# An attention and routed-expert block: last sum on VectorE, hits in bfloat16, products of zeros in three standstills

### What is the reference?

```python
h = _layernorm(x, axis=-1) * (1 + ca) + sa
x = x + ga * _L0_attn_ref(h, wave_w, wave_b, kernel_w, kernel_b, out_w)
h = _layernorm(x, axis=-1) * (1 + cb) + sb
x = x + gb * _L0_ffn_ref(h, router_w, router_b, expert_w, expert_b)
...
# in _L0_ffn_ref
_, top_k_indices = jax.lax.top_k(routing_weights, 2)
mask = jax.nn.one_hot(top_k_indices, 8).sum(axis=-2)
out = einsum('bse,ehd,bsd->bsh', mask, expert_w, h) + einsum('bse,eh->bsh', mask, expert_b)
```

### What was edited?

The sum with `x` goes to VectorE for all units, in iteration `i` for unit `i-2`, at the end of VectorE's list; ScalarE's copy and TensorE's product with `x` are gone, and stores and the next biases wait for VectorE. `hit` and the identity that it is multiplied with are bfloat16; ScalarE makes that identity once. The zero products are 5 for 2 ahead of the first unit, 18 for 9 in iteration -1, and new ones stand in iteration 0 (38), 1 (18) and 2 (12).

```diff
-        hit = sb("hit", [P, BT, 2, NP * E]);
+        hit = sb("hit", [P, BT, 2, NP * E], BF16); ident16 = sb("ident16", [P, P], BF16);
...
             def store(n):
-                if n < LATE - 1:
-                    sp.wait_ge(a_out, n + 1)
-                else:
-                    sp.wait_ge(v_out, n - LATE + 2)
+                sp.wait_ge(v_out, n + 1)
...
-            def total(n):
-                act.wait_ge(t_out, n + 1)
-                nc.scalar.activation(of_x(n), moe_bank(n)[:, 0:tiles(n) * C].rearrange("p (a c) -> p a c", c=C),
-                                     ACT.Copy).then_inc(a_out, 1)
...
                 if i == -1:
                     clear(3)
+                    act.wait_ge(d_first, 16)
+                    nc.scalar.activation(ident16[:, :], ident, ACT.Copy).then_inc(a_id, 1)
...
-                run(i, -2, total)
                 run(i, 2, norm1)
...
                 second(i, 0, set_ends, 1)
+                run(i, -2, total)
...
-            warm_up(2)
+            warm_up(5)
             pe.wait_ge(d_first, 16)
...
             def back_mk(n):
                 pe.wait_ge(v_hit, n + 1)
+                if n == 0:
+                    pe.wait_ge(a_id, 1)
...
-                        ins = mm(pL[0:NP * E, bt * P:(bt + 1) * P], hit[:, bt, k, :], ident,
+                        ins = mm(pL[0:NP * E, bt * P:(bt + 1) * P], hit[:, bt, k, :], ident16[:, :],
...
                     elif n == LAST:
-                        pe.wait_ge(v_out, 1)
+                        pe.wait_ge(v_out, LATE)
                     elif n > 0:
-                        pe.wait_ge(a_out, n)
+                        pe.wait_ge(v_out, n)
...
             def back_out(n):
                 pe.wait_ge(a_moe, before(n + 1))
                 for bt in range(tiles(n)):
-                    dst = moe_bank(n)[:, bt * P:(bt + 1) * P]
-                    if n < LATE - 1:
-
-                        pe.wait_ge(v_x2, n + 1)
-                        mm(dst, ident, of_x(n)[:, bt, :], start=True, stop=False)
-                        ins = mm(dst, moeT[:, bt * P:(bt + 1) * P], ident, start=False, stop=True)
-                    else:
-                        ins = nc.tensor.transpose(dst, moeT[:, bt * P:(bt + 1) * P], ident)
+                    ins = nc.tensor.transpose(moe_bank(n)[:, bt * P:(bt + 1) * P], moeT[:, bt * P:(bt + 1) * P], ident)
...
                 if i == -1:
-                    warm_up(9)
+                    warm_up(18)
                 run(i, -2, back_experts, 0)
                 second(i, -2, back_experts, 1)
+
+                if i == 1:
+                    warm_up(18)
+                elif i == 2:
+                    warm_up(12, pT[0])
                 run(i, -1, back_x2T)
                 if i > 0:
                     warm_up(4, pT[0])
                 run(i, -1, back_logits)
-                if i > 0:
+
+                if i == 0:
+                    warm_up(38)
+                elif i > 0:
                     warm_up(2, pT[0])
```

More of the change, by code:

```diff
@@ L173, in build @@
         d_out = sem("d_out")
-        g_zero = sem("g_zero"); a_zero = sem("a_zero"); v_zero = sem("v_zero")
+        g_zero = sem("g_zero"); a_zero = sem("a_zero"); a_id = sem("a_id"); v_zero = sem("v_zero")
         v_kbp = sem("v_kbp"); v_ebp = sem("v_ebp"); v_modT = sem("v_modT"); v_gate = sem("v_gate")
@@ L193, in build @@
         t_mk = sem("t_mk"); a_mk = sem("a_mk"); t_mb = sem("t_mb"); v_hm = sem("v_hm")
-        t_moe = sem("t_moe"); a_moe = sem("a_moe"); t_out = sem("t_out"); a_out = sem("a_out"); v_out = sem("v_out")
+        t_moe = sem("t_moe"); a_moe = sem("a_moe"); t_out = sem("t_out"); v_out = sem("v_out")
         block = ctx.enter_context(nc.Block())
@@ L907, in total @@
                 nc.vector.tensor_tensor(of_x(n), moe_bank(n)[:, 0:tiles(n) * C].rearrange("p (a c) -> p a c", c=C),
-                                        of_x(n), ALU.add).then_inc(v_out, 1)
+                                        of_x(n),
+                                        ALU.add).then_inc(v_out, 1)
             start()
```

### Where does the old version spend its time?

How to read it: one execution, slowest core, us unless ns; L and a number is a source line. 1 busy time by engine, 2 the same in 40 slices (tenths; PEclk the granted TensorE clock), 3 DMA queues, 4 the chain that set the end, 5 groups by cost and what they waited for, 6 DMA issues and landing times.

```text
span 308.4 us, 5553 instructions
## 1 busy us (share of the span) xinstructions
PE 270.5 (88%) x1919; PEld 196.6 (64%) x1926; DVE 267.3 (87%) x555; ACT 232.6 (75%) x646; POOL 64.1 (21%) x59
## 2 busy tenths in 40 slices
PE   6680983999499999999999999999999999899995
PEld 2430732784388567875797579848784778577664
DVE  7979987999969789999999999979999999783462
ACT  4775778799967998799879988898679756754301
POOL 3103401620443010800280016202530200010100
PEclk9965767799959999999999999999999999999999
DMA  5630000020000400050005000320023002300101
GB/s 170 216 85 1 2 0 0 0 71 2 0 2 9 148 1 2 1 173 0 1 2 173 0 0 2 95 81 1 2 58 115 1 1 64 109 2 0 36 0 51
DMA packets 12011, 12.93 MB, mean 42 GB/s; under 512 B 1021, under 2 KB 10960, under 8 KB 11216
## 3 DMA queue, kind: packets, MB, share of 16 engines
q1 hardware_dynamic: 11540, 12.19, 13.4%
q10 hardware_dynamic: 444, 0.40, 0.5%
HBM read 10.44 MB, written 2.15 MB: 41 GB/s over the span
## 4 chain that ended last, share of the span: by engine, by line
PE 50%; ACT 18%; DVE 16%; issue 8%; DMA 5%; POOL 1%; ACTq 0%; DVEq 0%; POOLq 0%
PE pE L1134 9%; PE pT L1051 7%; PE pR L1051 6%; DVE AT L834 5%; PE pL L1110 5%; PE pR L1028 4%; ACT A L499 4%; DMA mkb<-mask_rows 3%; ACT xn L399 3%; PE pY L1065 3%; PE pY L1134 3%; PE pL L1102 2%; ACT c L482 2%; DVE hm L901 2%; PE pT L985 2%
## 5 line engine op out<-in xcount | busy, mean ns | idle before, releaser
L798 DVE COPY_PREDICATED T<-mask,T 128x672 f32<-128x672 int16 (+11 forms) x54 | 83.1, 1539 | 0.5
L834 DVE TENSOR_TENSOR AT<-T,c 128x2064 f32<-128x2064 f32 x32 | 72.4, 2305 | 0.0
L499 ACT ACTIVATE A<-pT 128x512 f32<-128x512 f32 x64 | 34.9, 596 | 23.7 <-PE pT L1051 23.5
L1134 PE MATMUL pE<-hm,late 128*128 128x256 f32 x224 | 52.6, 386 | 0.0
L1134 PEld LDWEIGHTS pE<-hm,late 128*128 128x128 f32 x224 | 41.2, 190 | 6.6
L1051 PE MATMUL pT<-first,AT 128*128 128x128 f32 x256 | 36.4, 289 | 9.2 <-DVE AT L844 9.2
L315 POOL TENSOR_SCALAR ve<-sq 128x4 f32<-128x4 f32 (+1 forms) x14 | 8.3, 590 | 173.8 <-ACT xn L365 173.8
L321 POOL TENSOR_TENSOR rs<-ve,mhalf 128x4 f32<-128x4 f32 (+1 forms) x18 | 32.9, 1827 | 46.6 <-DVE ve L711 39.8
L1051 PEld LDWEIGHTS pT<-first,AT 128*128 128x128 f32 x256 | 31.2, 150 | 15.2 <-DVE AT L844 10.8
L499 ACT ACTIVATE A<-pR 128x512 f32<-128x512 f32 x64 | 35.2, 610 | 1.0 <-PE pR L1051 1.0
L901 DVE TENSOR_TENSOR hm<-mkb,h2T 128x2048 f32<-128x2048 bf16 x13 | 29.8, 2289 | 6.5 <-DMA mkb<-mask_rows 6.5
(11 more groups left out here) (149 smaller groups left out, 418.8 us busy)
## 6 DMA issues: line engine op xcount, KB each, us to landing
mkb<-mask_rows SPq DMA_DIRECT2D x6, 1024.0 KB, 5.3
x<-in_x SPq DMA_DIRECT2D x7, 256.0 KB, 5.9
out<-x SPq DMA_DIRECT2D x7, 256.0 KB, 5.7
late<-in_late SPq DMA_DIRECT2D x1, 592.0 KB, 3.9
mkb<-mask_rows SPq DMA_DIRECT2D x1, 512.0 KB, 3.8
x<-in_x SPq DMA_DIRECT2D x2, 128.0 KB, 3.5
wmod<-in_wmod ACTq DMA_DIRECT2D x1, 256.0 KB, 4.1
out<-x SPq DMA_DIRECT2D x2, 128.0 KB, 3.5
```

Source lines behind the costliest of these rows:

```text
L499: nc.scalar.activation(A[b][:, m, 2 * j:2 * j + 2, :].rearrange("p h l -> p (h l)"), four_banks(k)[:, :], ACT.Copy).then_inc(a_A, 1)
L798: nc.vector.copy_predicated(rows[:, :, :, j0:j1], spread(mask[:, k, 0:w, j0:j1], [P, w, H, j1 - j0], 2), rows[:, :, :, j0 + (1 << bit):j1 ...
L834: nc.vector.tensor_tensor(AT[:, bt, :, :].rearrange("p h (j r) -> p h j r", r=BLK), spread(T[n % 2][:, bt, 0:H, 0:NB], [P, H, NB, BLK], 3) ...
L1134: ins = mm(dst, weT[:, e, :], hm[b][:, e, :], start=False, stop=(e == E - 1))
```

### How fast was the old version?

| | before |
|---|---|
| median of 3 runs | 308.44 us (308.04 to 310.49) |
| the profiled execution's own time | 310.25 us |
| its span in the profile | 308.4 us |
| TensorE busy | 270.5 us (88%) |
| VectorE busy | 267.3 us (87%) |
| ScalarE busy | 232.6 us (75%) |
| granted TensorE clock, mean | 0.938 of full |
| granted clock, 12 to 25, 25 to 40, 40 to 55 us | 0.71, 0.68, 0.66 |
| granted clock, 55 to 70, 70 to 85, 85 to 100 us | 0.88, 1.00, 0.77 |
| granted clock, 100 to 280 us | 1.00 |
| hit products' share of the chain of waits (L1110) | 4.6% |
| VectorE busy in the last 36.8 us | 17.53 us |

### Faster or slower?

Change in run time: -3.7%.

| | before | after |
|---|---|---|
| median | 308.24 us (304.91 to 310.49, 4 runs) | 296.51 us (295.26 to 298.49, 4 runs) |
| ratio to before | | 0.963, 95% interval 0.958 to 0.969 |
| the profiled execution's own time | 310.25 us | 298.49 us |
| its span | 308.4 us | 296.7 us |
| mean granted TensorE clock in it | 0.938 | 0.982 |

The kernel became 3.7% faster, about twice the gain that was forecast. Page of the changed kernel: busy time by engine, the granted clock in 40 slices, and the chain that ended last.

The account below looks back on a forecast made before the run. TensorE's order of work and VectorE's sum share the 32.2 us steady limit. 308.4 - 1.5 (steady) - 1.5 (end) - 3 (clock) = 302.4 us, put at 302.8 us for small delays; range 299.0 to 306.5 us.

Parts of the forecast that it names:

- The clock in the first iterations: First three iterations: new zero products fit TensorE's standstills with the clock at its upper level, counted as 3 us.
- about 8 us of half-clock work: Before 94 us: half-clock work on the chain of waits adds up to roughly 8 us, 3 us of it counted.
- The steady iterations: Steady stage: VectorE, at 31.7 of 32.2 us with the sum, limits the gain; 0.3 us for each of five, 1.5 us.
- at most 0.5 us: Steady iteration: the most it can give, as VectorE with the added 0.69 us sum has 31.7 of 32.2 us.
- the 2.6 us that were forecast: TensorE per iteration: fewer products with x, plain transpose and shorter hit products take 2.6 us off its work.
- The end: Last 36.8 us: hit products lie on the chain of waits, so their full cut of about 1.5 us comes through.
- The other side: Clock falls before the 38 products, following transposes start 6 us late, time 312 us; slower by over 1% given 0.06.

### Why was the prediction wrong?

The forecast was 302.8 us with a range of 299.0 to 306.5 us; the kernel took 296.51 us. The direction was right and both causes were named, but three terms were too small. A stage is here the stretch between the starts of TensorE's transposes into the gate of two units that follow each other: stage 0 is the first 43.51 us of the kernel before, the stages 3 to 6 are its steady iterations of 32.2 us (32.4 us the last), the stages 7 and 8 and the part after them are its end.

**The clock in the first iterations: forecast 3 us, measured 6.9 us.** This is the step that failed by most. I had counted about 8 us of half-clock work on the chain of waits before 94 us and then took less than half of it, "as ScalarE and VectorE are busy too". Both numbers were too small. By the pieces of the chain the half clock cost some 11 us in the first three stages (an estimate: 4.4, 3.7 and 3.3 us), and with the zero products alone, where the kernel took 303.88 us beside 310.5 us, these stages were 6.9 us shorter in the trace: 3.8, 0.2 and 2.9 us. So a good half of the cost came back, most of it in the first and the third stage, and nearly nothing in the second. VectorE's load left room for it, though not everywhere: before the change it was idle for 5.3 us of the first 43.51 us (but only 0.2 us between 25 and 40 us), 3.2 us of the 30.27 us of the next stage and 5.0 us of the 34.70 us of the third. Why the second stage gave so little is not shown. With only the zero products up to iteration 0 (5, 18 and 38) stage 0 fell by 3.6 us, and with only those of iterations 1 and 2 (18 and 12) stage 2 fell by 2.9 us.

**The steady iterations: forecast 1.5 us, measured 3.9 us.** The forecast let each of five iterations gain 0.3 us, with VectorE's load at 31.7 us after taking on the sum. The direction of the argument held: VectorE is the new limit, busy 31.32 us of 31.56 us, and its share of the chain rose from 16% to 47%. But its load was 0.4 us less than I had added up. I had put the 0.69 us of the sum on the highest of three steady iterations of the kernel before (31.05, 30.84 and 29.84 us), and with the sum alone on VectorE the next instruction began 0.60 us after it. So "at most 0.5 us" per iteration was wrong: of the four iterations in the stages 3 to 6 two gained 0.6 to 0.7 us each, one 0.9 us and the last, where ScalarE has less to do (26.8 us busy in place of 28.9 us), 1.7 us, which I had not told apart. TensorE's busy time fell by 2.0 us per iteration and not by the 2.6 us that were forecast, which cost nothing, as it no longer set the length.

**Less work in half-clock time: not in the forecast.** The shorter hit and output products also act in the third iteration, part of which ran at half clock. With the zero products taken out of the changed kernel it took 301.84 us beside 310.5 us; stage 2 was 2.1 us shorter there, with the clock still down to 0.78 between 85 and 100 us. This part overlaps with the zero products: with both, stage 2 fell by 3.6 us and not by 5.0 us.

**The end: forecast 1.5 us, and 1.9 us without the zero products.** The mechanism (hit products on the chain of the last units) was right: with the bfloat16 hits alone the part after stage 8 fell from 26.21 to 24.23 us, with the sum alone it stayed at 26.26 us. In the profiled execution of the whole change it was lost again, because the clock fell twice, at about 255 and 276 us, as the expert products show:

```profile
255.05 5.41 PE L1130 MATMUL pE<-hm,late 128*128 128x256 f32 x16
...
275.88 3.68 PE L1130 MATMUL pY<-hm,late 128*128 128x256 f32 x8
```

At full clock, in the changed kernel without the new zero products, the same products took 3.72 and 1.99 us. Set against that kernel, the falls cost about 1.7 us each in stage 7 and in the part after stage 8. The executions of the changed kernel with the clock at 0.993 and 1.000 took 295.3 and 295.4 us, those with 0.982 took 297.6 and 298.5 us.

**The other side, 312 us by zero products at half speed, did not happen.** The forecast's way to a slower kernel was that the clock fell ahead of the 38 products of iteration 0. They took 8.37 us, at full clock, and ended 0.49 us before the transposes.

The main cause of the outcome, stated by itself: the change does two things of about equal worth. Filling TensorE's standstills keeps its clock up through the first 100 us, at 1.00 in five of six stretches from 12 us on and at 0.89 in one (6.6 us of the median, ratio 0.979, when done alone), and taking 2.0 us per iteration off TensorE's list (31.20 to 29.20 us busy) moves the steady limit from TensorE to VectorE and shortens the end (8.7 us of the median, ratio 0.974, when done alone). Neither the hits nor the sum alone does the second: alone they give ratios of 0.989 and 0.995, and 31.77 and 32.27 us per steady iteration against 31.52 us with both.

Why the sum alone gains nothing in a steady iteration was read from the traces and not tried by a kernel: GpSimd's power, caught behind VectorE's product pair for 6.0 instead of 1.0 us, stood only half a microsecond behind TensorE's list. What stays open is the late fall of the clock. In stage 7 it shows in the two profiles that have all the zero products and in none of the other six, and behind stage 8 clearly in that of the whole change alone, while another execution of the whole change had a mean clock of 1.000; TensorE's standstills there are much alike (0.95 us ahead of the fall, 0.94 us in a kernel where the clock stayed up). No run tells chance from cause.

### What carries over to other kernels?

When a kernel's granted clock is low in a stretch whose chain of waits runs over TensorE, add up the half-clock excess on that chain, stage by stage, from its pieces, and take it as the most that filling the standstills can give. Here a good half came back: 3.8 of about 4.4 us, 0.2 of 3.7 us and 2.9 of 3.3 us, with the zero products alone. The stage in which VectorE had the least idle time (3.2 us against 5.3 and 5.0 us) gave the least; whether that is the reason was not tried. When several engines are each over 90% busy in a loop, look up how far behind the limiting list the second chain stands before you price a relief: here it was 0.5 us, so one cut alone gave 0.43 us or nothing, and the two cuts together 0.68 us. A tiny instruction on GpSimd can be that second chain.

### What did the runs show of the hardware?

- A power of 128x4 numbers on GpSimd took 1.01 us, or 6.00 us when VectorE's two products with both operands in SBUF (4.52 us together) began 0.34 us after it; the pair itself was not longer.
- A clock that was kept at 1.00 up to 40 us did not stay up by itself: with no fill in the standstills after it, the stretch from 40 to 55 us was granted 0.66. With the standstills of iterations 1 and 2 filled, and the earlier ones not, that stretch was granted 1.00.
- The same TensorE program does not get the same clock each time: in five traces without the early fills, stage 0 took 41.8 to 44.5 us. From 12 to 25 us the kernel before was granted 0.71 and the one with zero products in iterations 1 and 2 only was granted 0.86.
- Float32 transposes ran at the upper level: eight in 1.03 us with 1.00 granted, and 1.91 us at 0.50. The Trainium skill, page "TensorE: Matmul & The Clock Gate", part 4 "PE-mode transpose", says that in one kernel's context the upper level does not engage for transposes; in these rows they run at whichever level the stretch is granted, so the measurement decides.
